# BitNet stage with stationary weights and 256 moving tokens, and another order of weight tiles in the MLP stage

## The chip, the cores and the metric

The kernel runs on all eight cores of one Trainium2 chip. Each core computes one of the eight sequences of the batch (2048 tokens of 1024 features) with its own copy of the weights, and no core talks to another. The time is in microseconds of device time of the slowest core. A row of the profile names the engine (PE is TensorE's matmul, PEld its weight load, DVE VectorE, ACT ScalarE, POOL GpSimd, SP SyncE), the line of the kernel, and the tiles as written<-read.

## The reference

One transformer layer and then a BitNet feed-forward layer, each inside a residual and a final normalisation. The BitNet part, which the change rewrites, is this:

```
def _weight_quant(w):
    scale = 1.0 / jnp.clip(jnp.mean(jnp.abs(w)), 1e-05)
    return jnp.clip(jnp.round(w * scale), -1.0, 1.0) / scale      # ternary
def _act_quant(x):                                                # one scale for each token
    scale = 127.0 / jnp.clip(jnp.max(jnp.abs(x), axis=-1, keepdims=True), 1e-05)
    return jnp.clip(jnp.round(x * scale), -128.0, 127.0) / scale
def _bitlinear(x, w):
    return jnp.einsum('bsi,oi->bso', _act_quant(x), _weight_quant(w))
x = _layernorm(x + attention_and_mlp(x))       # attention with RoPE, 16 heads, causal; MLP 1024 -> 4096 -> 1024, gelu
gate = jax.nn.silu(_bitlinear(x, w_gate)); up = _bitlinear(x, w_up)   # 1024 -> 4096
x = _layernorm(x + _bitlinear(gate * up, w_down))                     # 4096 -> 1024
```

The inner activations, 4096 features for each token, need their own maximum for each token before they are rounded.

## The kernel before

The five engine programs are written out by hand, and semaphores order them. The stages follow each other: projections (to some 250 us of the profile), attention with the output projection (to 586 us), the MLP (to 1080 us) and the BitNet stage.

**MLP stage.** Four chunks of 512 tokens. For a chunk TensorE computes 32 inner tiles (`c_up`, L648), then for each of four token tiles of 128 the down projection of 64 matmuls (L718), opened by two bias matmuls (L707) into one of two PSUM tiles `p_mlp`. Token tile t takes the PSUM tile that VectorE's evacuation `c_evac(t - 2)` has given back with its last instruction (L1054, semaphore `c_q`). VectorE has a second job here: it turns the 96 tiles of the three BitNet weight matrices into ternary fp8 (`c_ternary`, three instructions, L1022, L1023 and L1026); SP loads each tile into one of three buffers and POOL stores it back. One list, `c_order`, says in which order evacuations, weight tiles and the chunk loads of SP come:

```
for _c in range(4):
    c_order += [("wq", next(_w)) for _ in range((11, 19, 19, 19)[_c])]
    if _c < 3:
        c_order.append(("tr", _c + 1))
    for _t in range(4 * _c, 4 * _c + 4):
        if _c < 3:
            c_order += [("wq", next(_w)) for _ in range(2)]
        c_order.append(("evac", _t))
```

W1 comes in eight loads; the last two are issued while the first chunk already runs. Each load has its own semaphore `w1_ld`, awaited at every fourth inner tile.

**BitNet stage.** 16 token tiles of 128. The tokens are stationary: for each of eight output pieces of 512 columns, `d_gate_up` does eight gate and eight up matmuls (L741) with the transposed quantised x tile as weights (bf16) and 512 columns of fp8 weights moving. ScalarE applies silu with the token's scale (L1295), VectorE multiplies by up and its scale (L1085), takes the maximum of each two pieces (L1090), and one tile later quantises the whole row in four parts (`d_quant`, L1105 and L1108). TensorE transposes each part of 1024 in eight transposes (`d_trh`, L434), ScalarE copies it (`d_hqt`, L1267), and `d_down` does 64 matmuls (L754) for a token tile. VectorE adds the residual (L1117), computes statistics, POOL the inverse root, VectorE the norm (L1128), and POOL stores. `d_trx` transposes the x tile of a later token tile. TensorE's order for a token tile t is gate and up of t with the first two parts of t - 1 transposed between them, then `d_down` of t - 1 with the other transposes between its quarters.

## Time and profile before

| | us |
|---|---|
| three runs | 1801.30, 1806.67, 1800.69 (median 1801.3) |
| the profiled execution | 1800.24 |
| span of its slowest core (core 1) | 1798.7 |
| spans of cores 0 to 7 | 1781.4, 1798.7, 1785.0, 1797.3, 1786.1, 1793.5, 1785.7, 1795.2 |
| TensorE busy | 1654.0 (92%) |
| VectorE busy | 1048.2 (58%) |
| ScalarE busy | 693.9 (39%) |

The profiled execution is 1.5 us longer than its span. Busy shares are averages over stages with different limits; a busy TensorE is a busy queue of pipelined matmuls, so that the pace is to be read from the distance of two starts. In the span from 1200 us to 1700 us TensorE is busy all the time at a granted clock of 1.00, VectorE 41 to 51% of it.

### The profile page before, as it was taken

To read this page: it belongs to the slowest core of one execution; us is meant where nothing else is said; L and a number is where in the kernel's file an instruction comes from. 1 tells how busy PE (TensorE), PEld (TensorE's weight loads), DVE (VectorE), ACT (ScalarE), POOL (GpSimd) and SP (SyncE) were. 2 spreads that over 40 slices of the span, in tenths; PEclk is the share of its full clock that TensorE was granted. 3 is DMA by queue.
4 is the path that set the end of the run, shared out by engine and by line. 5 is a ranking of instruction groups with operands and counts; after the bars stand their busy time and mean duration, and the time that the engine had idled before them with its cause. 6 is when DMAs were issued, how large, how long until landed. Compare 5 with 4: busy or idle time off the path is not lost.

```text
span 1798.7 us, 29956 instructions; the slowest of 8 cores (1781.4 to 1798.7 us)
## 1 busy us (share of the span) xinstructions
PE 1654.0 (92%) x10156; PEld 782.5 (44%) x10156; DVE 1048.2 (58%) x1702; ACT 693.9 (39%) x916; POOL 227.9 (13%) x339
## 2 busy tenths in 40 slices
PE   4788988888888996999999998999999999999997
PEld 2333433344444442444444443444444444444443
DVE  5657755666544666778878754444444444444443
ACT  3446756789999232340311302222222222222221
POOL 2000014322222111111222210000000000000000
PEclk9899989999999997999999999999999999999999
DMA  9759677554567589686685773000000000011000
GB/s 188 172 149 250 212 188 176 170 165 162 175 159 183 180 232 317 208 275 216 200 247 182 227 273 147 1 30 30 30 30 30 30 30 30 31 39 38 24 24 36
DMA packets 82166, 246.73 MB, mean 137 GB/s; under 512 B 10713, under 2 KB 27225, under 8 KB 79074
## 3 DMA queue, kind: packets, MB, share of 16 engines
q1 hardware_dynamic: 61874, 163.01, 29.5%
q0 software_dynamic: 14384, 58.73, 12.7%
q10 hardware_dynamic: 5760, 23.07, 3.8%
q8 instruction: 86, 1.41, 0.3%
q14 instruction: 62, 0.51, 0.1%
HBM read 216.44 MB, written 53.50 MB: 150 GB/s over the span
## 4 chain that ended last, share of the span: by engine, by line
PE 63%; DVE 14%; DMA 9%; issue 7%; ACT 5%; SPq 1%; DVEq 1%; POOL 0%; ACTq 0%; POOLq 0%
PE p_d L754 12%; PE p_g L741 12%; PE p_u L741 12%; PE p_h L648 7%; PE p_mlp L718 6%; ACT b_pt L1209 4%; PE p_ac L555 3%; PE p_st L528 3%; DMA c_wst<-wgt 3%; PE p_trd L434 2%; DMA scr_b<-a_bhml 2%; DVE a_tr L844 1%; DMA a_wst<-wgt 1%; PE p_mi L598 1%; PE p_hj L478 1%
## 5 line engine op out<-in xcount | busy, mean ns | idle before, releaser
L1209 ACT ACTIVATE b_pt<-p_st,a_bneg 128x1024 bf16<-128x1024 f32 (+1 forms) x288 | 286.2, 1072 | 48.6 <-PE p_st L528 46.0
L1085 DVE SCALAR_TENSOR_TENSOR d_h<-p_u,g_dcu,d_sg 128x512 f32<-128x512 f32 x128 | 95.9, 750 | 326.4 <-PE p_u L741 325.8
L741 PE MATMUL p_g<-d_wg,d_xqt 128*128 128x512 fp8e4 x1024 | 243.4, 381 | 5.7 <-DVE d_h L1085 4.4
L741 PE MATMUL p_u<-d_wu,d_xqt 128*128 128x512 fp8e4 x1024 | 242.1, 379 | 0.0
L754 PE MATMUL p_d<-d_wd,d_hqt 128*128 128x512 fp8e4 x1024 | 231.1, 379 | 0.9 <-ACT d_hqt L1267 0.9
L648 PE MATMUL p_h<-c_xn2t,c_w1b 128*128 128x512 bf16 x1024 | 225.6, 381 | 1.5 <-DVE g_wcol L1015 1.5
L718 PE MATMUL p_mlp<-c_w2b,c_h1t 128*128 128x512 bf16 x1024 | 226.1, 382 | 0.0
L1295 ACT ACTIVATE d_sg<-p_g,g_dcg 128x512 f32<-128x512 f32 x128 | 87.9, 687 | 315.0 <-PE p_g L741 314.9
L1241 ACT ACTIVATE c_h1t<-p_h,c_cols 128x512 bf16<-128x512 f32 x128 | 88.0, 687 | 287.1 <-PE p_h L648 282.9
L718 PEld LDWEIGHTS p_mlp<-c_w2b,c_h1t 128*128 128x128 bf16 x1024 | 100.8, 98 | 122.6 <-issue 3.6
L648 PEld LDWEIGHTS p_h<-c_xn2t,c_w1b 128*128 128x128 bf16 x1024 | 100.3, 98 | 122.2 <-issue 4.1
L741 PEld LDWEIGHTS p_u<-d_wu,d_xqt 128*128 128x128 bf16 x1024 | 100.3, 98 | 121.3 <-issue 0.8
L741 PEld LDWEIGHTS p_g<-d_wg,d_xqt 128*128 128x128 bf16 x1024 | 99.1, 98 | 120.4 <-issue 7.7
L754 PEld LDWEIGHTS p_d<-d_wd,d_hqt 128*128 128x128 bf16 x1024 | 98.2, 98 | 110.8 <-issue 1.1
L555 PE MATMUL p_ac<-a_KV,b_pt 128*128 128x65 bf16 x2176 | 123.4, 196 | 15.3 <-DVE b_an L906 12.6
L460 PE MATMUL p_hj<-a_xnt,a_wqkv 128*128 128x512 bf16 x512 | 122.3, 396 | 10.9 <-ACT a_KV L1176 6.4
L1267 ACT ACTIVATE d_hqt<-p_trd 128x1024 bf16<-128x1024 bf16 x64 | 65.4, 1024 | 171.4 <-PE p_trd L434 171.4
L528 PE MATMUL p_st<-b_qt,a_KV 64*128 64x512 bf16 (+3 forms) x640 | 111.2, 357 | 22.0 <-ACT b_pt L1209 18.4
L555 PEld LDWEIGHTS p_ac<-a_KV,b_pt 128*128 128x128 bf16 x2176 | 85.5, 98 | 81.3 <-issue 81.3
L1545 POOL TENSOR_TENSOR b_pt<-b_pt,a_mask 128x256 bf16<-128x256 bf16 (+1 forms) x96 | 83.1, 868 | 196.6 <-ACT b_pt L1209 192.9
L844 DVE SCALAR_TENSOR_TENSOR a_tr<-p_hj,c_cols,a_cs 128x1024 f32<-128x1024 f32 x64 | 79.9, 1281 | 31.7 <-PE p_hj L460 24.6
L1022 DVE TENSOR_SCALAR c_wst<-c_wst,g_wcol 128x1024 f32<-128x1024 f32 x96 | 72.2, 752 | 35.8 <-DMA c_wst<-wgt 19.5
(146 smaller groups left out, 1666.4 us busy)
## 6 DMA issues: line engine op xcount, KB each, us to landing
a_wst<-wgt SPq DMA_DIRECT2D x32, 512.0 KB, 5.0
a_wst<-wut SPq DMA_DIRECT2D x32, 512.0 KB, 5.5
c_wst<-wgt SPq DMA_DIRECT2D x32, 512.0 KB, 7.0
c_wst<-wut SPq DMA_DIRECT2D x32, 512.0 KB, 5.2
c_wst<-wdt SPq DMA_DIRECT2D x32, 512.0 KB, 5.0
scr_w<-c_wq POOLq DMA_DIRECT2D x96, 128.0 KB, 5.2
c_wmc<-wdt ACTq DMA_DIRECT2D x20, 512.0 KB, 7.4
b_xt<-x SPq DMA_DIRECT2D x16, 512.0 KB, 4.7
```

The costliest lines, as they stand in the source:

```text
L460: mm = pe.matmul(p[:], s_wqkv[:, w0:w0 + 128], s_xnt[c % 2][:, k * 512:(k + 1) * 512], start=(k == 0), stop=(k == 7), skip_group_check=True)
L528: mm = pe.matmul(p[:, s0:s0 + 512 - q0], s_kv[side * 64:(side + 1) * 64, hp * KVW + kt * 128:hp * KVW + (kt + 1) * 128], s_qt[side * 64:(s ...
L555: mm = pe.matmul(p_ac[side][:, qb * 128:qb * 128 + 65], s_pt[n % 4][:, s0:s0 + 128], s_kv[:, v0:v0 + 65], start=(kt == 0 and qb == 0), sto ...
L648: mm = pe.matmul(p_h[n % 4][:], s_w1b[:, w0:w0 + 128], s_xn2t[:].rearrange("p (q k n) -> p q k n", q=4, k=8)[:, :, k, :], start=(k == 0), ...
L718: mm = pe.matmul(p_mlp[t % 2][:, h2 * 512:(h2 + 1) * 512], s_h1t[:, ic * 512 + qs * 128:ic * 512 + (qs + 1) * 128], s_w2b[:, ic * DM + h2 ...
L741: mm = pe.matmul(p[n % 2][:], s_xqt[t % 2][:, k * 128:(k + 1) * 128], w8[:, k * INNER + oc * 512:k * INNER + (oc + 1) * 512], start=(k == ...
L754: mm = pe.matmul(p_d[:, h2 * 512:(h2 + 1) * 512], s_hqt[t % 2][:, k * 128:(k + 1) * 128], s_wd8[:, k * DM + h2 * 512:k * DM + (h2 + 1) * 512],
L844: v.scalar_tensor_tensor(s_tr[half][:].rearrange("p (a n) -> p a n", a=2), src, s_bqk[:, 2 * u + half:2 * u + half + 1], cs[:, 512 - 512 * ...
L1085: v.scalar_tensor_tensor(h[:, oc * 512:(oc + 1) * 512], p_u[n % 2][:], s_dcu[:, t:t + 1], s_sg[n % 2][:], ALU.mult, ALU.mult).then_inc(d_h, 1)
L1209: a.activation(s_pt[n % 4][:].rearrange("p (s q) -> p s q", s=2)[:, :, lo:512], p_st[n % 2][:].rearrange("p (s q) -> p s q", s=2)[:, :, lo ...
L1241: a.activation(s_h1t[:, ic * 512:(ic + 1) * 512], p_h[n % 4][:], AF.Gelu, bias=s_b1c[:, ic:ic + 1]).then_inc(c_gel, 1)
L1295: a.activation(s_sg[n % 2][:], p_g[n % 2][:], AF.Silu, scale=s_dcg[:, t:t + 1]).then_inc(d_s, 1)
```

## The change

In the BitNet stage the tokens are worked in 8 chunks of 256 and the roles of `d_gate_up` are exchanged: 128 columns of fp8 weights are stationary, the transposed x of 256 tokens moves. A pair (i, 16 for each chunk) fills one gate bank and one up bank with two output tiles of 128 features by 256 tokens, in 32 matmuls of 256 columns. Gate, up and the inner activations then stand with features on partitions and tokens in columns, as the down projection wants them, so that `d_trh`, its copies and `s_hq` go. The scales of a token now belong to columns: for each chunk VectorE builds two diagonal 128x128 f32 tiles of the scales (`d_diag`), TensorE multiplies ones by them (`d_row`, f32, 256 columns), and ScalarE copies the row, alike in all partitions, to SBUF; one row for the gate's scale (D) and one for the quantising factor (F). VectorE multiplies gate in PSUM by the row (`d_scale_g`), ScalarE does the silu, VectorE multiplies by up (`d_mul_u`). The maximum over features is taken by reductions over every 256th element (`d_max_of`), then two f32 matmuls against an identity transpose the 128x256 partial maxima (`d_max`) and VectorE reduces them. Quantising (`d_quant`) takes three instructions instead of two. The down projection is done in four quarters (token tile, half of the output) of 32 matmuls, and y with its statistics in halves. The evacuation of the last MLP token tile is cut in three and put behind the first pairs. In the MLP stage the list has 5, 21, 22 and 20 weight tiles, and the last two loads of W1 share a semaphore. The SP queue asks for x tiles ahead of residual tiles.

Old bodies that the kernel above prints are left out of the diff.

```diff
...
-    s_hq = [sb(f"d_hq{i}", [128, INNER], BF16, stD) for i in range(2)]
-    s_hqt = [sb(f"d_hqt{i}", [128, INNER], BF16, stD) for i in range(2)]
...
+    s_hqt = [sb(f"d_hqt{i}", [128, 32 * 256], BF16, stD) for i in range(2)]
+    s_fr = sb("d_fr", [128, 256], F32, stD)
...
+    s_dia = sb("d_dia", [128, 256], F32, stD)
...
-    s_h = [sb(f"d_h{i}", [128, INNER], F32, stD) for i in range(2)]
+    s_h = sb("d_h", [128, 32 * 256], F32, stD)
...
-    p_trd = [p_tr0, ps("p_trd1", [128, 1024], BF16, stD)]
-    p_d = ps("p_d", [128, 1024], F32, stD)
+    p_rw = ps("p_rw", [128, 512], F32, stD)
+    p_d = [ps(f"p_d{i}", [128, 512], F32, stD) for i in range(2)]
...
-    w1_ld = [sem(f"w1_ld{i}") for i in range(8)]; w2_ld = [sem(f"w2_ld{i}") for i in range(4)]
+    w1_ld = [sem(f"w1_ld{i}") for i in range(7)]; w2_ld = [sem(f"w2_ld{i}") for i in range(4)]
...
-        c_order += [("wq", next(_w)) for _ in range((11, 19, 19, 19)[_c])]
+        c_order += [("wq", next(_w)) for _ in range((5, 21, 22, 20)[_c])]
...
+    NCH, NPR = 8, 16
+    d_rows = [("D", 0), ("D", 1)]
+    for _c in range(NCH):
+        d_rows.append(("F", _c))
+        if _c + 2 < NCH:
+            d_rows.append(("D", _c + 2))
+    d_rno = {row: i for i, row in enumerate(d_rows)}
...
+        def d_x(t):
             pe.wait_ge(dq_ld[t % 2], 16 * (t // 2 + 1))
-            transpose8(d_bank(("x", t)), s_xq[t % 2]).then_inc(d_tp, 1)
+            if t:
+                pe.wait_ge(d_tc, t)
+            transpose8(p_trd, s_xq[t % 2]).then_inc(d_tp, 1)
+        def d_row(row):
+            i = d_rno[row]
+            pe.wait_ge(d_dg, i + 1)
+            if i:
+                pe.wait_ge(d_rc, i)
+            pe.matmul(p_rw[:, 256:512], s_onesf[:], s_dia[:], start=True, stop=True,
+                      skip_group_check=True).then_inc(d_rm, 1)
+        def d_max(c):
+            pe.wait_ge(d_mx, c + 1)
+            pe.wait_ge(d_rc, d_rno[("F", c)])
+            if c == 0:
+                pe.wait_ge(c_xt, 64)
+            for tt in range(2):
+                ts = slice(tt * 128, (tt + 1) * 128)
+                mm = pe.matmul(p_rw[:, ts], s_mx[0][:, ts], s_identd[:], start=True, stop=True,
+                               skip_group_check=True)
+            mm.then_inc(d_mt, 1)
...
-                pe.wait_ge(w1_ld[ic // 4], 16)
+                pe.wait_ge(w1_ld[min(ic // 4, 6)], 16 if ic < 24 else 32)
...
-                    if t == 15 and ic == 16:
-                        d_trx(0)
+                    if t == 15 and ic in (16, 24):
+                        d_x((ic - 16) // 8)
...
+        def d_gate_up(c, i):
+            n = NPR * c + i
+            if i == 0:
+                pe.wait_ge(d_tc, 2 * c + 2)
+            for p, w8, ld, done, free in ((p_g, s_wg8, g8_ld, d_g, d_s), (p_u, s_wu8, u8_ld, d_u, d_h)):
+                if n >= 2:
+                    pe.wait_ge(free, n - 1)
+                if n == 0:
+                    pe.wait_ge(ld, 128)
+                for half in range(2):
+                    for k in range(8):
+                        w0 = k * INNER + (2 * i + half) * 128
+                        mm = pe.matmul(p[n % 2][:, half * 256:(half + 1) * 256], w8[:, w0:w0 + 128],
+                                       s_xqt[c % 2][:, k * 256:(k + 1) * 256],
+                                       start=(k == 0), stop=(k == 7), skip_group_check=True)
                 mm.then_inc(done, 1)
...
+        def d_down(c, q, lo, hi):
+            m, tt, h2 = 4 * c + q, q // 2, q % 2
+            if lo == 0 and m >= 2:
+                pe.wait_ge(e_y, m - 1)
+            for j in range(lo, hi):
+                if q == 0 and j % 4 == 0:
+                    pe.wait_ge(d_q, 8 * c + j // 4 + 1)
+                if m == 0 and j % 16 == 0:
+                    pe.wait_ge(d8_ld[j // 16], 32)
+                mm = pe.matmul(p_d[m % 2][:], s_hqt[c % 2][:, j * 256 + tt * 128:j * 256 + (tt + 1) * 128],
+                               s_wd8[:, j * DM + h2 * 512:j * DM + (h2 + 1) * 512],
+                               start=(j == 0), stop=(j == 31), skip_group_check=True)
+            if hi == 32:
                 mm.then_inc(d_dn, 1)
...
         pe.wait_ge(c_q, 15)
...
+        d_row(("D", 0))
+        for c in range(NCH + 1):
+            if c < NCH:
+                for i in range(NPR):
+                    d_gate_up(c, i)
+                    if c + 1 < NCH and i in (5, 9):
+                        d_x(2 * c + 2 + (i - 5) // 4)
+                    if c + 1 < NCH and i == 12:
+                        d_row(("D", c + 1))
+                    if c == 1 and i == 0:
+                        d_max(0)
+                    if c == 1 and i == 1:
+                        d_row(("F", 0))
+            if c == 1:
                 pe.wait_ge(c_q, 16)
...
+            if c:
+                for q in range(4):
+                    if c < NCH and q < 2:
+                        cut = (20, 8)[q]
+                        d_down(c - 1, q, 0, cut)
+                        if q:
+                            d_row(("F", c))
+                        else:
+                            d_max(c)
+                        d_down(c - 1, q, cut, 32)
+                    else:
+                        d_down(c - 1, q, 0, 32)
...
-            x, ty = s_x01[t % 2], s_tiny
+            c_evac_sum(t)
+            c_evac_max(t)
+            c_evac_quant(t)
+        def c_evac_sum(t):
+            x = s_x01[t % 2]
...
-            elif kind == "evac":
+            elif kind == "evac" and i < 15:
                 c_evac(i)
...
-        def d_h_of(t, oc):
-            n = 8 * t + oc
+        def d_diag(row, cols):
+            i = d_rno[row]
+            v.wait_ge(*((d_rm, i) if i else (q_st[2], 16 * 24)))
+            dv.inc(v.tensor_scalar(s_dia[:, 0:128], s_ident[:], cols[:, 0:1], None, ALU.mult))
+            dv.inc(v.tensor_scalar(s_dia[:, 128:256], s_ident[:], cols[:, 1:2], None, ALU.mult))
+            v.wait_ge(dv.sem, dv.n)
+            v.drain().then_inc(d_dg, 1)
+        def two(ap):
+            return ap[:].rearrange("p (a n) -> p a n", a=2)
+        def d_scale_g(c, i):
+            n = NPR * c + i
+            if i == 0:
+                v.wait_ge(d_rc, d_rno[("D", c)] + 1)
+            v.wait_ge(d_g, n + 1)
+            v.tensor_mul(two(p_g[n % 2]), two(p_g[n % 2]),
+                         s_dcr[c % 2][:].unsqueeze(1).to_broadcast([128, 2, 256])).then_inc(d_gs, 1)
+        def d_mul_u(c, i):
+            n = NPR * c + i
             v.wait_ge(d_u, n + 1)
             v.wait_ge(d_s, n + 1)
...
+            if c:
+                v.wait_ge(d_q, 8 * (c - 1) + i // 2 + 1)
+            v.tensor_mul(s_h[:, i * 512:(i + 1) * 512], p_u[n % 2][:], s_sg[n % 2][:]).then_inc(d_h, 1)
+        def d_max_of(c, lo, hi):
+            v.wait_ge(d_h, NPR * c + hi)
+            if lo == 0 and c:
+                v.wait_ge(d_mt, c)
+            chained(v.tensor_reduce(s_mx[1 if lo else 0][:],
+                                    s_h[:, lo * 512:hi * 512].rearrange("p (j n) -> p n j", n=256),
+                                    AX.X, ALU.max, apply_absolute_value=True))
+            if lo:
+                r = v.tensor_max(s_mx[0][:], s_mx[0][:], s_mx[1][:])
+                if hi == NPR:
+                    r.then_inc(d_mx, 1)
+                else:
+                    chained(r)
+        def d_scale_h(c):
+            ty, cs = s_tiny, slice(2 * c, 2 * c + 2)
+            v.wait_ge(d_mt, c + 1)
+            chained(v.tensor_reduce(ty[:, 0:2], p_rw[:, 0:256].rearrange("p (a n) -> p a n", a=2),
+                                    AX.X, ALU.max))
+            chained(v.tensor_mul(ty[:, 0:2], ty[:, 0:2], s_dcu[:, cs]))
+            chained(v.tensor_scalar(ty[:, 2:4], ty[:, 0:2], 1e-5, None, ALU.max))
+            dv.inc(v.tensor_scalar(s_cbd[:, cs], ty[:, 2:4], 1.0 / 127.0, s_wcol[:, 0:1], ALU.mult, ALU.mult))
+            chained(v.reciprocal(ty[:, 4:6], ty[:, 2:4]))
+            chained(v.tensor_scalar(ty[:, 4:6], ty[:, 4:6], 127.0, None, ALU.mult))
+            chained(v.tensor_mul(ty[:, 6:8], ty[:, 4:6], s_dcu[:, cs]))
+            d_diag(("F", c), ty[:, 6:8])
+        def d_quant(c, g):
+            hs = s_h[:, g * 1024:(g + 1) * 1024]
+            if g == 0:
+                v.wait_ge(d_rc, d_rno[("F", c)] + 1)
+            chained(v.tensor_mul(hs.rearrange("p (a n) -> p a n", a=4), hs.rearrange("p (a n) -> p a n", a=4),
+                                 s_fr[:].unsqueeze(1).to_broadcast([128, 4, 256])))
+            chained(v.tensor_scalar(hs, hs, MAGIC, None, ALU.add))
+            if c >= 2 and g == 0:
+                v.wait_ge(d_dn, 4 * (c - 1))
+            v.tensor_scalar(s_hqt[c % 2][:, g * 1024:(g + 1) * 1024], hs, MAGIC, None,
                             ALU.subtract).then_inc(d_q, 1)
...
+        def d_y(c, q):
+            m, t, h2 = 4 * c + q, 2 * c + q // 2, q % 2
+            y, hs = s_y[t % 2], slice(h2 * 512, (h2 + 1) * 512)
+            v.wait_ge(d_dn, m + 1)
+            if h2 == 0:
+                v.wait_ge(dx_ld[t % 2], 16 * (t // 2 + 1))
+                if t >= 2:
+                    v.wait_ge(o_st[t % 2], 16 * (t // 2))
+            v.scalar_tensor_tensor(y[:, hs], p_d[m % 2][:], s_cbd[:, t:t + 1], s_x2t[t % 2][:, hs],
                                    ALU.mult, ALU.add).then_inc(e_y, 1)
...
+            v.wait_ge(e_y, m + 1)
+            chained(v.bn_stats(s_bn[:, 6 * h2:6 * h2 + 6], y[:, hs]))
+            if h2:
+                chained(v.bn_aggr(s_mv[:, 0:2], s_bn[:]))
+                v.tensor_scalar(s_mv[:, 1:2], s_mv[:, 1:2], LNEPS, None, ALU.add).then_inc(e_v, 1)
         def d_norm(t):
             y = s_y[t % 2]
...
                             ALU.subtract, ALU.mult).then_inc(e_n, 1)
             v.wait_ge(e_n, t + 1)
...
+        d_diag(("D", 0), s_dcg[:, 0:2])
+        for c in range(NCH):
+            for i in range(NPR):
+                d_scale_g(c, i)
+                if c == 1:
+                    if i == 0:
+                        d_scale_h(0)
+                    if i % 2 == 0:
+                        d_quant(0, i // 2)
+                elif c:
+                    if i == 0:
+                        d_y(c - 2, 3)
+                    if i < 3:
+                        d_quant(c - 1, 5 + i)
+                    if i == 3:
+                        d_norm(2 * c - 3)
+                d_mul_u(c, i)
+                if c == 0 and i in (1, 3, 5):
+                    (c_evac_sum, c_evac_max, c_evac_quant)[i // 2](15)
+                if i in (3, 7, 11, 14, 15):
+                    d_max_of(c, {3: 0, 7: 4, 11: 8, 14: 12, 15: 15}[i], i + 1)
+                if c + 1 < NCH and i == 10:
+                    d_diag(("D", c + 1), s_dcg[:, 2 * c + 2:2 * c + 4])
+            if c:
+                d_scale_h(c)
+                d_quant(c, 0)
+                d_y(c - 1, 0)
+                d_quant(c, 1)
+                d_y(c - 1, 1)
+                d_quant(c, 2)
+                d_norm(2 * c - 2)
+                d_y(c - 1, 2)
+                d_quant(c, 3)
+                d_quant(c, 4)
+        d_y(NCH - 2, 3)
+        d_quant(NCH - 1, 5)
+        d_norm(2 * NCH - 3)
+        d_quant(NCH - 1, 6)
+        d_quant(NCH - 1, 7)
         for q in range(4):
...
+            d_y(NCH - 1, q)
+            if q % 2:
+                d_norm(2 * NCH - 2 + q // 2)
...
+                        in_=scr_w8[1][:, ks].bitcast(BF16)).then_inc(u8_ld, 16)
+        def d_ev_x(t):
+            c, tt = t // 2, t % 2
+            a.wait_ge(d_tp, t + 1)
+            if c >= 2:
+                a.wait_ge(d_u, NPR * (c - 1))
+            a.activation(s_xqt[c % 2][:].rearrange("p (k n) -> p k n", n=256)[:, :, tt * 128:(tt + 1) * 128],
+                         p_trd[:].rearrange("p (k n) -> p k n", n=128), AF.Copy).then_inc(d_tc, 1)
+        def d_ev_row(row):
+            i = d_rno[row]
+            a.wait_ge(d_rm, i + 1)
+            if row == ("F", 0):
+                a.wait_ge(xq_st, 16 * 16)
+            a.activation(s_dcr[row[1] % 2][:] if row[0] == "D" else s_fr[:], p_rw[:, 256:512],
+                         AF.Copy).then_inc(d_rc, 1)
+        d_ev_x(0)
+        d_ev_x(1)
...
+                        in_=scr_w8[2][:, ks].bitcast(BF16)).then_inc(d8_ld[i // 2], 16)
+        d_ev_row(("D", 0))
+        for c in range(NCH):
+            for i in range(NPR):
+                n = NPR * c + i
+                a.wait_ge(d_gs, n + 1)
                 if n >= 2:
                     a.wait_ge(d_h, n - 1)
...
+                a.activation(s_sg[n % 2][:], p_g[n % 2][:], AF.Silu).then_inc(d_s, 1)
+                if c + 1 < NCH and i in (5, 9):
+                    d_ev_x(2 * c + 2 + (i - 5) // 4)
+                if c + 1 < NCH and i == 12:
+                    d_ev_row(("D", c + 1))
+                if c == 1 and i == 0:
+                    d_ev_row(("F", 0))
+            if c:
+                d_ev_row(("F", c))
...
-        d_load_xq(0)
-        d_load_xq(1)
+        sp.dma_start(out=s_identd[:], in_=identd_in).then_inc(c_xt, 16)
+        for t in range(4):
+            d_load_xq(t)
         sp.wait_ge(c_w2, 16)
         sp.wait_ge(xq_st, 16 * 16)
         for i in range(2):
             sp.wait_ge(x2_st[i], 16 * 8)
         d_load_x2(0)
         d_load_x2(1)
...
+        for c in range(NCH):
+            for t in (2 * c + 4, 2 * c + 5):
+                if t < NT:
+                    d_load_xq(t)
+            for t in (2 * c, 2 * c + 1):
+                if t >= 2:
+                    d_load_x2(t)
         for i in range(2):
             sp.wait_ge(o_st[i], 16 * 8)
...
-            g.dma_start(out=s_w1b[:, cs], in_=w1_in[:, cs]).then_inc(w1_ld[i], 16)
+            g.dma_start(out=s_w1b[:, cs], in_=w1_in[:, cs]).then_inc(w1_ld[min(i, 6)], 16)
```

## Rows read from the trace of the kernel before

**Rows 1.** Groups of TensorE's instructions, BitNet stage: count | busy us, mean ns | idle before, releaser.
```profile
L741 PE MATMUL p_g<-d_wg,d_xqt 128*128 128x512 fp8e4 x1024 | 243.4, 381 | 5.7 <-DVE d_h L1085 4.4 <-ACT d_xqt L1267 1.4
...
L754 PE MATMUL p_d<-d_wd,d_hqt 128*128 128x512 fp8e4 x1024 | 231.1, 379 | 0.9 <-ACT d_hqt L1267 0.9
...
L434 PE MATMUL p_trd<-c_ident,d_hq 128*128 128x128 bf16 x512 | 38.9, 219 | 0.0
```

**Rows 2.** Waits in the MLP stage: total us, times, longest.
```profile
PE p_mlp L707 <- DVE c_xqc L1054: 19.7, 3, 17.3
```

**Rows 3.** Timeline of TensorE, MLP stage: start, length, count, idle before.
```profile
642.80 19.16 PE L648 MATMUL p_h<-c_xn2t,c_w1b 128*128 128x512 bf16 x88
...
676.48 13.98 PE L718 MATMUL p_mlp<-c_w2b,c_h1t 128*128 128x512 bf16 x64
707.79 1.01 PE L707 MATMUL p_mlp<-c_b2r,c_one 128*128 128x512 bf16 x2 [17.34 <-DVE c_xqc L1054]
708.60 16.27 PE L718 MATMUL p_mlp<-c_w2b,c_h1t 128*128 128x512 bf16 x64
```

**Rows 4.** Timeline of VectorE, MLP stage.
```profile
673.68 0.69 DVE L1026 TENSOR_SCALAR c_wq<-c_wst 128x1024 fp8e4<-128x1024 f32 x1 [0.17 <-DVE c_wst L1023]
...
697.77 1.22 DVE L1033 TENSOR_TENSOR c_x<-c_x,p_mlp 128x1024 f32<-128x1024 f32 x1
...
707.82 0.75 DVE L1022 TENSOR_SCALAR c_wst<-c_wst,g_wcol 128x1024 f32<-128x1024 f32 x1 [0.18 <-DVE c_xqc L1054]
...
712.60 1.21 DVE L1033 TENSOR_TENSOR c_x<-c_x,p_mlp 128x1024 f32<-128x1024 f32 x1
...
752.53 0.75 DVE L1022 TENSOR_SCALAR c_wst<-c_wst,g_wcol 128x1024 f32<-128x1024 f32 x1 [0.18 <-DVE c_xqc L1054]
...
813.92 1.21 DVE L1033 TENSOR_TENSOR c_x<-c_x,p_mlp 128x1024 f32<-128x1024 f32 x1
```

**Rows 5.** Timeline of POOL's queue, the two last loads of W1.
```profile
634.42 1.10 POOL L1532 DMA_DIRECT2D c_w1b<-w  x2
```

**Rows 6.** These two loads on core 1, issue to landing.
```profile
DMA to landing us min/median/max: 9.6/12.6/15.5
```

**Rows 7.** The same two loads on core 3.
```profile
DMA to landing us min/median/max: 13.8/16.7/19.6
```

**Rows 8.** Timeline of TensorE, BitNet stage.
```profile
1191.96 0.61 PE L434 MATMUL p_trd<-c_ident,d_hq 128*128 128x128 bf16 x8
1192.41 3.62 PE L754 MATMUL p_d<-d_wd,d_hqt 128*128 128x512 fp8e4 x16
1195.86 0.61 PE L434 MATMUL p_trd<-c_ident,d_hq 128*128 128x128 bf16 x8
```

**Rows 9.** Timeline of TensorE, attention stage.
```profile
399.97 0.42 PE L555 MATMUL p_ac<-a_KV,b_pt 128*128 128x65 bf16 x8
400.23 0.39 PE L616 MATMUL p_tb<-c_ident,b_an 128*128 128x128 bf16 x4
```

**Rows 10.** Timeline of TensorE, the f32 matmul of the weight sums.
```profile
591.56 0.28 PE L682 MATMUL p_ac<-c_wac,c_onesf 128*128 128x2 f32 x2
```

**Rows 11.** Groups of VectorE's instructions by shape.
```profile
L1085 DVE SCALAR_TENSOR_TENSOR d_h<-p_u,g_dcu,d_sg 128x512 f32<-128x512 f32 x128 | 95.9, 750 | 326.4 <-PE p_u L741 325.8 <-DVE c_xqc L1054 0.2
...
L1090 DVE TENSOR_REDUCE g_hm<-d_h 128x1 f32<-128x1024 f32 x64 | 78.1, 1220 | 6.6
...
L1105 DVE TENSOR_SCALAR d_h<-d_h,g_tiny 128x1024 f32<-128x1024 f32 x64 | 47.6, 744 | 0.1
...
L941 DVE TENSOR_TENSOR b_xt<-b_xt,b_x 128x1024 f32<-128x1024 f32 x16 | 19.5, 1219 | 1.7 <-DVEq L969 1.5
...
L918 DVE TENSOR_TENSOR b_x<-p_mi,b_xt 128x512 f32<-128x512 f32 x28 | 19.3, 690 | 36.2 <-PE p_mi L598 33.5 <-DVEq L969 2.6
...
L1097 DVE TENSOR_SCALAR g_tiny<-g_tiny 128x1 f32<-128x1 f32 x16 | 2.5, 154 | 1.7
```

**Rows 12.** Silu on ScalarE.
```profile
L1295 ACT ACTIVATE d_sg<-p_g,g_dcg 128x512 f32<-128x512 f32 x128 | 87.9, 687 | 315.0 <-PE p_g L741 314.9
```

185 lines of the change are left out of this document (23 added, 162 removed).

## The prediction

> **What bounds the kernel now.** I read the groups of instructions by line first. In the BitNet stage TensorE is the bound: the gate, up and down matmuls and the transposes of the quantised inner activations stand there with idle times of 5.7 us, 0.9 us and nothing in front of them, all at the stage's start and end [rows 1]. So there a gain has to come from TensorE's own stream, and VectorE counts only where its order makes TensorE wait. In the MLP stage the waits tell the other half: TensorE waits 19.7 us in three places for VectorE's last quantising instruction of a token tile [rows 2]. The timeline has 17.34 us of it in one place, ahead of token tile 2; then the clock is down for a while: 64 matmuls take 16.27 us there and 13.98 us elsewhere [rows 3]. VectorE's timeline says why. The evacuation of token tile 0 starts at 697.8, though its matmuls ended near 676.0, since thirteen ternary weight tiles stand ahead of it in VectorE's order, which come at the pace of their DMAs [rows 4].
>
> **MLP stage.** The new order puts 5, 21, 22 and 20 weight tiles ahead of the four chunks' evacuations, where 11, 19, 19 and 19 stood; the two tiles ahead of each evacuation of the first three chunks stay. Sizes from [rows 4]: an evacuation takes 10.05 us and ends in the increment that TensorE wants, two tiles take 4.78 us, so evacuation to evacuation is 14.8 to 14.9 us, against 14.24 us of TensorE for a token tile. With their DMA waits 21 tiles took 61.4 us, of which 50.6 is work (21 x 2.41).
> So seven tiles stand ahead of evacuation 0; the seventh was over at 674.4 [rows 4], before tile 0's matmuls end, so evacuation 0 starts at once. The stall of 17.34 goes, with 2.7 for the slow clock behind it (16.27 - 13.98, and 0.4 at the bias), and so do the other two of 2.35 in all: **-22.4**.
> Added: (a) TensorE comes earlier by some 20 us and VectorE has two more tiles ahead of evacuation 4. Evacuation 3 then ends 11.9 us after its TensorE tile; 23 tiles with the same 10.8 us of DMA waits are 66.2 us, and 9.9 to the increment: 88.0, against 55.25 + 28.48 = 83.7 us until TensorE asks. That is 4.3; less 0.4 for a tile loaded meanwhile, 3.9. (b) One tile later it is 1.5, as VectorE is slower per tile by 0.6 and has the partial sum of the down weights to add. (c) In the third chunk 24 tiles stand where 21 did: 2.3, and 0.7 on the tile behind. (d) The semaphores of the last two loads of W1 become one, so inner chunk 24 waits for both. It starts at 642.80 + 3 x 1.73 = 648.0 [rows 3]. The loads are issued at 634.42 and 635.0 [rows 5], and the slower lands 15.5 us later, at 650.5 [rows 6]: 2.5 us on the slowest core. On core 3 it takes 19.6 us [rows 7] and costs 4.1 more; that core's span was 1.4 shorter and may become the slowest; I add 1.5 for it. Sum (a) to (d): 3.9 + 1.5 + 3.0 + 4.0 = 12.4. MLP stage: **-10.0**; without DMA waits (a) and (c) go, -17; with waits twice as long -3.
>
> **BitNet stage, TensorE's stream.** Gone are 64 groups of eight transposes of the inner activations. Start to start a group takes 0.45 us (1191.96 to 1192.41) [rows 8]: **-28.5**. 2048 matmuls of 512 columns become 4096 of 256. 16 of 512 take 3.45 us, 215.6 ns each; eight of 128 columns, each with a weight load of its own, 0.445 us, 55.6 ns [rows 8]. The line through both gives 109 ns for 256 columns: 446.5 against 441.6 us, **+4.9**. In attention, matmuls of 65 columns with their own weights go at 0.26 / 8 = 33 ns [rows 9], so a load of 128 columns hides under 107 ns of streaming. The fp8 type of the stationary side has no row; bounds are 107.8 (half of 215.6, +0) and 115 ns (+29). The down matmuls stay 1024 of 512.
> New are f32 matmuls: 16 rows (128x128 ones against a 256-column diagonal) and 8 pairs that transpose the maxima. The one f32 matmul in the trace has two passes, 0.28 us with its latency and 0.07 us a pass [rows 10], for 2 columns. With 0.07 for a pass and 0.417 ns a column (the slope above) a row costs 0.35 us and a pair 0.49; with two slots a column 0.57 and 0.71. 16 and 8 of them are 9.5 to 14.8; the middle with what the surrounding loads hide: **+11**, bounds 8 and 28 (passes that cost little more than bf16 ones; twice the dearer price, if f32 weight loads stand uncovered). The FP8 and Floating Point Precision page of the Trainium skill ("TensorE Precision Notes") has four passes for true FP32; the trace's two records would each hold two, a row would be 0.57 us, and the sum would end 3 us higher.
>
> **BitNet stage, VectorE's order.** Prices [rows 11]: scale of gate in PSUM, 512 f32, 0.75 (bound: 0.69 as the two-tensor add); multiply by up 0.69; reduction 1.06 ns an element, so four pairs 2.3, three 1.8; quantising 1024 elements is 1.22 + 0.74 + 0.70 with 0.12 of chaining, 2.8; y of 512 with its statistics 1.6 or 2.1; norm 0.8; scales and diagonal, ten small dependent ones of 0.15 and their gaps, 2.7. Silu is 0.69 on ScalarE [rows 12]. A chunk of 256 tokens is 23 + 11 + 22.4 + 7.4 + 1.6 + 3.5 = 69 us, under TensorE's 55.8 + 27.6 + 2.5 = 86. What counts is bursts. TensorE has two banks for gate and two for up: pair n+2 waits for the silu and the product of pair n. A pair is 3.49 us of TensorE.
> A usual boundary, from the end of a chunk's gate/up: the maxima are ready at 3.6, TensorE takes them at 4.3 (20 down matmuls), the row comes at 9.2, VectorE quantises from 10.5. Five quantising steps, three y and a norm end at 30.6; down ends at 28.8. Then pair 0 holds y and a quantising step (product at 37.2, wanted 37.5), pairs 1 and 2 one step each: 0.70 + 2.8 + 0.62 = 4.1 us against 3.49, stalls 0.4 and 0.6, and pair 3 with norm and reduction 0.6: 1.6 x 6 = **+9.5**, bounds 0 and 20 (a step of 2.6 or 3.1 us).
> Chunk 1 does chunk 0's eight quantising steps among its own pairs with no down phase to hide them. Pair 0 waits for scale and row (product at 12.5, wanted at 9.95: 2.6), six later pairs lose 0.5 to 0.9, and the maxima come 2.5 late: **+8.5**.
> Last chunk: after down(6) only three quantising steps are left to do, behind y, while down(7) waits at its 20th, 24th and 28th block: 2.5 + 2.7 + 1.9 = **+7**.
> Start: the evacuation of token tile 15 is cut into three behind pairs 1, 3 and 5, TensorE loses about 3 for it instead of 5.7 [rows 1]: **-2.7**; down's wait for its first copy goes, **-0.9**; half the last y and one of two statistics, **-1.1**.
> ScalarE loses its 64 copies and gains 16 short ones, far from its limit. The SP queue asks for x tiles ahead of residual tiles; each lands a chunk before its use. Neither moves the end.
> BitNet stage: -28.5 - 2.7 - 0.9 - 1.1 + 4.9 + 11 + 9.5 + 8.5 + 7 = **+7.7**.
>
> **Sum.** -10.0 + 7.7 = -2.3 on the profiled execution's 1800.2 us: 1797.9. The median shown is 1.1 above that execution, so 1799; the opposite errors are unequal (more of my added stalls can shrink to nothing than can double), so I give 1798.
>
> **Rivals.** *Bursts absorbed* (0.38): VectorE's steps overlap a little more than priced, boundaries cost 2, chunk 1 5, the tail 5, f32 9, the DMA waits of the MLP stage fall: -15 there and -28.5 - 4.7 + 4.9 + 9 + 12 = -7.3 here, 1778. For it: each boundary stall is a difference of 0.3 to 0.6 us a pair. Against it: chunk 1 has 64 us of VectorE in 58 of TensorE.
> *Reductions slow* (0.17), on the other side: the new maxima read every 256th element. If the stride costs time, at double price a chunk's reductions take 20 us instead of 10, the last ones delay the maxima past 4.3 (+1.9) and the one behind pair 3 adds 2.3: 4.5 x 6 + 10 + 2 = 39 more, 1837. It passes zero gain at about 1.06 of the price, and slower by 0.3% at 1.2. For it: no row reads so. Against it: nothing but that.
> *Weight loads not hidden* (0.05): in a row of 109 ns each ns more is 4.1 us; slower from 2 ns on; if 8 ns of each load stayed exposed, the time would be 1831. [rows 9] speak against it. TensorE: Matmul & The Clock Gate in the Trainium skill ("Back-to-back issue gap") has pairs of load and matmul at 81 ns for 128 columns; with that 27 ns on top 256 columns would take 134 ns and the kernel 1900 us. The 55.6 ns of [rows 8] disagrees.
> *As summed* (0.40): 1788 to 1808.
>
> **Numbers.** A kernel like this can be told from no change from about 0.3% (5.4 us). Range 1776 to 1816: it takes in the absorbed case and the summed one with its upper bounds for f32 and boundaries, and leaves out most of the slow reductions and the weight loads. Faster: the absorbed case, 0.38, and 0.05 of the summed one, 0.43. Slower: the two slow rivals, 0.22, and 0.05 of the summed one, 0.27. Same: the other 0.30 of it.
>
> **What the new profile would show.** The wait ahead of token tile 2 gone, small ones ahead of tiles 6, 7 and 10; a short wait for W1 at inner chunk 24; eight matmuls of 256 columns in 0.87 us; f32 rows of 0.35 to 0.57 us; idle TensorE behind VectorE's product in chunk 1, about 1.6 us at each later boundary, three waits of 2 to 3 us in the last down. Wrong would be: a strided reduction of four pairs far from 2.3 us, quantising far from 2.8, a pitch over 111 ns, or DMA waits that shift with the order.

## The result and the profile after

The changed kernel is slower by 2%: the ratio of its time to that of the kernel before is 1.020 (95% interval 1.018 to 1.023). The profiled execution took 1838.1 us, the one nearest to it 1834.4, against 1800.7 to 1806.7 before. Three of its five executions showed one die at a lower clock and are left out of the ratio, though its plain median of 1872.2 us counts them. The forecast of 1798 was too low by 40 us, and the time lies above its range of 1776 to 1816.

The busy times of core 2, the slowest, on the page of the changed kernel:

```profile
PE 1662.2 (91%) x11756; PEld 967.7 (53%) x11756; DVE 1262.3 (69%) x1926; ACT 621.2 (34%) x868; POOL 246.9 (13%) x339
...
L767 PE MATMUL p_g<-d_xqt,d_wg 128*128 128x256 bf16 x2048 | 249.0, 276 | 19.6 <-ACT d_sg L1400 19.5
...
L767 PE MATMUL p_u<-d_xqt,d_wu 128*128 128x256 bf16 x2048 | 248.1, 275 | 6.4 <-DVE d_h L1145 6.3
L781 PE MATMUL p_d<-d_wd,d_hqt 128*128 128x512 fp8e4 x1024 | 231.0, 387 | 6.3 <-DVE d_hqt L1184 6.3
```

VectorE went from 58% to 69%, and the gate matmuls, which stood there with 5.7 us of idle time [rows 1], have 19.6, nearly all behind silu. The time is best compared stage by stage and core by core. The MLP stage reaches from the first W1 matmul to the first gate matmul, the BitNet stage from there to the start of the last down matmul. Means of the eight cores, in us:

| | MLP stage | BitNet stage |
|---|---|---|
| before | 491.5 | 707.1 |
| after | 491.1 | 745.2 (742.9 to 748.9) |
| forecast | 481.5 | 715.9 (7.7, and 1.1 that belongs to the tail) |

So nothing was gained in the first stage and 38.1 us were lost in the second. TensorE's waits there, on core 2 (engine, waiting instruction, what ended the wait; sum, times, longest):

```profile
PE p_g L767 <- ACT d_sg L1400: 19.5, 9, 3.1
PE p_rw L656 <- DVE d_mx L1156: 11.9, 8, 3.9
PE p_d L781 <- DVE d_hqt L1184: 6.3, 3, 2.8
PE p_u L767 <- DVE d_h L1145: 6.3, 10, 2.7
```

They add up to 44 us; the forecast had 28 for the start, the boundaries, chunk 1 and the tail (3 + 9.5 + 8.5 + 7). VectorE's instructions in that stage, forms kept apart (busy us, mean ns of one, idle before), answer to [rows 11]:

```profile
L1152 DVE TENSOR_REDUCE d_mx<-d_h 128x256 f32<-128x2048 f32 x24 | 88.1, 3669 | 3.0 <-DVE d_h L1145 1.2 <-DVE g_tiny L1085 0.2
L1179 DVE TENSOR_TENSOR d_h<-d_h,d_fr 128x1024 f32<-128x1024 f32 x64 | 78.1, 1220 | 24.3 <-ACT d_fr L1381 22.8
...
L1152 DVE TENSOR_REDUCE d_mx<-d_h 128x256 f32<-128x1536 f32 x8 | 22.3, 2788 | 0.8
```

Here is the surprise. A reduction of four pairs, 2048 elements read 1 KB apart, takes 3.67 us and one of three pairs 2.79, where the forecast had 2.3 and 1.8. The next two views show it at work in a usual chunk. VectorE around pair 3:

```profile
1346.47 0.69 DVE L1136 TENSOR_TENSOR p_g<-p_g,d_dcr 128x512 f32<-128x512 f32 x1
...
1350.40 0.69 DVE L1136 TENSOR_TENSOR p_g<-p_g,d_dcr 128x512 f32<-128x512 f32 x1
...
1354.33 0.69 DVE L1136 TENSOR_TENSOR p_g<-p_g,d_dcr 128x512 f32<-128x512 f32 x1
1354.92 0.81 DVE L1206 TENSOR_SCALAR d_y<-d_y,g_mv 128x1024 f32<-128x1024 f32 x1
1356.04 0.69 DVE L1145 TENSOR_TENSOR d_h<-p_u,d_sg 128x512 f32<-128x512 f32 x1 [0.31 <-ACT d_sg L1400]
1356.90 3.67 DVE L1152 TENSOR_REDUCE d_mx<-d_h 128x256 f32<-128x2048 f32 x1 [0.17 <-DVE d_h L1145]
1360.75 0.70 DVE L1136 TENSOR_TENSOR p_g<-p_g,d_dcr 128x512 f32<-128x512 f32 x1 [0.17 <-DVE d_mx L1152]
```

TensorE over this chunk, the start of the next and pair 3 of the one after it, and its two longest waits of chunks 0 and 1:

```profile
1102.28 3.57 PE L767 MATMUL p_g<-d_xqt,d_wg 128*128 128x256 bf16 x16 [3.11 <-ACT d_sg L1400]
...
1221.51 1.19 PE L656 MATMUL p_rw<-d_identd,d_mx 128*128 128x128 f32 x4 [3.94 <-DVE d_mx L1156]
...
1354.56 1.91 PE L767 MATMUL p_u<-d_xqt,d_wu 128*128 128x256 bf16 x16 [0.19 <-DVE d_h L1145]
...
1362.34 1.91 PE L767 MATMUL p_g<-d_xqt,d_wg 128*128 128x256 bf16 x16 [1.94 <-ACT d_sg L1400]
...
1403.52 0.68 PE L656 MATMUL p_rw<-d_identd,d_mx 128*128 128x128 f32 x4 [0.89 <-DVE d_mx L1156]
...
1443.85 1.91 PE L767 MATMUL p_u<-d_xqt,d_wu 128*128 128x256 bf16 x16 [0.19 <-DVE d_h L1145]
...
1541.25 3.20 PE L767 MATMUL p_g<-d_xqt,d_wg 128*128 128x256 bf16 x16 [1.94 <-ACT d_sg L1400]
```

Read them together. From scale to scale a pair with a quantising step takes VectorE 3.93 us (1346.47, 1350.40, 1354.33), while TensorE makes a pair in 3.49. So VectorE comes to pair 3 late. There it starts the reduction, and the next gate cannot be scaled before 1360.75; silu and with it TensorE wait 1.94 us. The last maxima are 0.89 late as well. A chunk lasts 89.3 us (1354.56 to 1443.85), 3.0 of it these waits; the forecast had 1.6. In chunk 0 the pieces of evacuation 15 stand in the same place and the wait is 3.11, after which 16 matmuls take 3.36 us instead of 1.75: the granted clock had gone from 2.4 to 1.2 GHz. Two chunks after the usual one shown, the same wait of 1.94 us was followed by the slow clock too (3.20 us instead of 1.91 at 1541.25); on the eight cores that happened behind 4 of 40 such waits. The forecast counted no slow clock behind new stalls.

TensorE's own stream came out as priced. The gate matmuls and the f32 row ahead of them:

```profile
1077.17 0.59 PE L645 MATMUL p_rw<-d_dia,c_onesf 128*128 128x256 f32 x2
1077.60 1.91 PE L767 MATMUL p_g<-d_xqt,d_wg 128*128 128x256 bf16 x16
1079.35 0.82 PE L767 MATMUL p_u<-d_xqt,d_wu 128*128 128x256 bf16 x6
```

Start to start, 16 matmuls of 256 columns take 1.75 us, 109 ns each, and a row 0.43.

In the MLP stage the wait ahead of token tile 2 is gone, and others came (core 2):

```profile
PE p_mlp L733 <- DVE c_xqc L1093: 9.5, 2, 4.8
PE p_h L674 <- DMA c_w1b<-w: 3.7, 1, 3.7
...
PE p_trd L443 <- DMA d_xq<-scr_xq: 0.8, 1, 0.8
```

### The profile page after: what moved, and what is told of

It reads as the page before. It is cut to its first block, busy times and chain, and to the rows that moved or that the text cites. A ratio compares the mean times of both kernels' runs of the same rounds, so it can differ in the third digit from the quotient of the medians.

```text
span 1836.5 us, 33640 instructions; the slowest of 8 cores (1822.4 to 1836.5 us)
## 1 busy us (share of the span) xinstructions
PE 1662.2 (91%) x11756; PEld 967.7 (53%) x11756; DVE 1262.3 (69%) x1926; ACT 621.2 (34%) x868; POOL 246.9 (13%) x339
## 4 chain that ended last, share of the span: by engine, by line
PE 44%; DVE 28%; DMA 10%; issue 10%; ACT 6%; SPq 1%; DVEq 1%; POOL 1%; ACTq 0%; POOLq 0%
PE p_d L781 9%; PE p_g L767 7%; PE p_u L767 6%; PE p_h L674 5%; PE p_mlp L744 4%; ACT b_pt L1313 4%; DVE d_mx L1152 4%; PE p_ac L564 3%; PE p_st L537 2%; DVE p_g L1136 2%; DVE d_h L1179 2%; PE p_hj L469 2%; DVE c_wst L1050 2%; DVE c_wst L1051 2%; DVE d_h L1145 2%
## 5 line engine op out<-in xcount | busy, mean ns | idle before, releaser
L767 PE MATMUL p_g<-d_xqt,d_wg 128*128 128x256 bf16 x2048 | 249.0, 276 | 19.6 <-ACT d_sg L1400 19.5
L1400 ACT ACTIVATE d_sg<-p_g 128x512 f32<-128x512 f32 x128 | 76.4, 597 | 531.2 <-DVE p_g L1136 531.2
L767 PE MATMUL p_u<-d_xqt,d_wu 128*128 128x256 bf16 x2048 | 248.1, 275 | 6.4 <-DVE d_h L1145 6.3
L767 PEld LDWEIGHTS p_g<-d_xqt,d_wg 128*128 128x128 fp8e4 x2048 | 201.2, 99 | 48.8 <-issue 21.6
L767 PEld LDWEIGHTS p_u<-d_xqt,d_wu 128*128 128x128 fp8e4 x2048 | 201.3, 99 | 34.5 <-issue 9.4
L1145 DVE TENSOR_TENSOR d_h<-p_u,d_sg 128x512 f32<-128x512 f32 x128 | 88.4, 691 | 97.2 <-ACT d_sg L1400 69.9
L537 PE MATMUL p_st<-b_qt,a_KV 64*128 64x512 bf16 (+3 forms) x640 | 111.5, 358 | 21.5 <-ACT b_pt L1313 17.9
L1152 DVE TENSOR_REDUCE d_mx<-d_h 128x256 f32<-128x2048 f32 (+2 forms) x40 | 115.9, 2898 | 5.0 <-DVE d_h L1145 1.7
L1700 POOL TENSOR_TENSOR g_mv<-g_mv,g_negh 128x1 f32<-128x1 f32 x16 | 26.5, 1656 | 601.4 <-DVE g_mv L1201 601.4
L1136 DVE TENSOR_TENSOR p_g<-p_g,d_dcr 128x512 f32<-128x512 f32 x128 | 88.9, 694 | 20.8 <-ACT d_dcr L1381 8.3
```

The source lines that it names most:

```text
L537: mm = pe.matmul(p[:, s0:s0 + 512 - q0], s_kv[side * 64:(side + 1) * 64, hp * KVW + kt * 128:hp * KVW + (kt + 1) * 128], s_qt[side * 64:(s ...
L767: mm = pe.matmul(p[n % 2][:, half * 256:(half + 1) * 256], w8[:, w0:w0 + 128], s_xqt[c % 2][:, k * 256:(k + 1) * 256], start=(k == 0), sto ...
L1136: v.tensor_mul(two(p_g[n % 2]), two(p_g[n % 2]), s_dcr[c % 2][:].unsqueeze(1).to_broadcast([128, 2, 256])).then_inc(d_gs, 1)
L1145: v.tensor_mul(s_h[:, i * 512:(i + 1) * 512], p_u[n % 2][:], s_sg[n % 2][:]).then_inc(d_h, 1)
L1152: chained(v.tensor_reduce(s_mx[1 if lo else 0][:], s_h[:, lo * 512:hi * 512].rearrange("p (j n) -> p n j", n=256), AX.X, ALU.max, apply_ab ...
```

## The experiments

Stage lengths are means of eight cores, read as above. The ratio is to the kernel before, run on the same chip.

**1. Adjacent elements.** The same reductions over the same number of elements, read next to each other; this leaves the maximum over the right elements out.

```
- s_h[:, lo * 512:hi * 512].rearrange("p (j n) -> p n j", n=256)
+ s_h[:, lo * 512:hi * 512].rearrange("p (n j) -> p n j", n=256)
```

> The changed kernel, with each reduction of the products taken over adjacent elements instead of elements 1 KB apart: same element counts, same outputs, same places in VectorE's order. It leaves out the maximum over the right elements, so its quantising scales are not those of the reference. Theory 1 (the far stride is what made a reduction of four pairs 3.67 us): four pairs take 2.2 to 2.4 us, three pairs 1.7 to 1.8, TensorE's waits in the BitNet stage fall from about 44 us to 15 to 25, and the stage from about 745 us to 710 to 725; the time comes to 1800 to 1815. Theory 2 (the price has nothing to do with the stride, for example it follows from many short outputs): four pairs stay at 3.6 us or so and the time at 1838. Theory 3 (the extra quantising instruction and the bursts at the boundaries make the excess): the reductions get cheaper, but the stage stays within 8 us of 745.

```profile
L1152 DVE TENSOR_REDUCE d_mx<-d_h 128x256 f32<-128x2048 f32 x24 | 54.9, 2286 | 3.0 <-DVE d_h L1145 1.2 <-DVE g_tiny L1085 0.2
```

Four pairs take 2.29 us now. BitNet stage 716.2 us, 29.0 less; waits 23.0 on core 2 instead of 44; ratio 1.011 (1.001 to 1.020). The price of the strided read accounts for 29 of the 38 us lost, and at the forecast's own price the stage comes within 0.3 us of the forecast's sum (715.9). Theory 1 holds here.

**2. Running maximum.** The same maxima without a long strided reduction: ScalarE writes the absolute values of a pair, VectorE's `d_run_max` takes their maximum with 512 running ones, and `d_last_max` is a reduction of 512 elements for pairs 14 and 15.

```
- if i in (3, 7, 11, 14, 15):
-     d_max_of(c, {3: 0, 7: 4, 11: 8, 14: 12, 15: 15}[i], i + 1)
+ if 1 <= i < 15:
+     d_run_max(c, i - 1)
+ if i >= 14:
+     d_last_max(c, i)
...
+ a.activation(s_sg[(n - 1) % 2][:], s_h[:, (i - 1) * 512:i * 512], AF.Abs).then_inc(a_sq, 1)
...
+ ab = s_sg[(NPR * c + i) % 2]
+ v.tensor_max(s_mxw[:], ab[:], s_mxw[:] if i else ab[:]).then_inc(a_rope, 1)
```

> The changed kernel, with the five large reductions of a chunk replaced: ScalarE takes the absolute value of each of the first 14 pairs (512 elements, about 0.6 us), VectorE keeps a running maximum (one contiguous maximum of 512 elements for each pair), and only pairs 14 and 15 go through a reduction of 512 elements. Same result. Theory 1 (long reductions hold TensorE up by standing in front of the next scaling of a gate): although VectorE has 14 instructions more for each chunk, no single one is over 1.3 us but the quantising ones, the waits for a gate behind pair 3, 7 and 11 (1.9 to 3.1 us each) go, and the stage comes to 705 to 722 us, the time to 1795 to 1815. Theory 3 (VectorE's sum of work is what counts, 64 to 66 us of 89 in a chunk): the work of a chunk stays within 2 us of what it was, so the stage stays at 740 to 750 and the time at 1830 to 1840.

The stage took 717.4 us. This run gives no ratio; its two fastest executions took 1811.5 and 1819.8 us. A kernel that computes the right maxima gets the same gain as the first experiment.

**3 and 4. The order of weight tiles, alone and with the shared semaphore**, put into the kernel before. Both have

```
- c_order += [("wq", next(_w)) for _ in range((11, 19, 19, 19)[_c])]
+ c_order += [("wq", next(_w)) for _ in range((5, 21, 22, 20)[_c])]
```

and for the fourth kernel

```
- pe.wait_ge(w1_ld[ic // 4], 16)
+ pe.wait_ge(w1_ld[min(ic // 4, 6)], 16 if ic < 24 else 32)
```

> The kernel before, with the order of the MLP weight tiles alone (5, 21, 22, 20 instead of 11, 19, 19, 19 tiles before the four groups of token tiles), W1's eight semaphores kept. Theory A (the predicted gain of the order is real, and the shared semaphore of the last two W1 parts took a part of it back): MLP stage 491.4 to 484 to 488 us, and no wait for W1 over 1.5 us. Theory B (the fuller later groups take the gain back by themselves, each new wait at token tiles 6 and 10 of 4.7 us costing another 2 to 3 us of half clock): 489 to 492 us, with the waits at tiles 6 and 10 as in the changed kernel.

> The kernel before with the tile order and the shared semaphore of the last two parts of W1, which is all that the change does to the MLP stage. Both theories: 491 us for the stage, as in the changed kernel, with a wait for W1 of 3.4 to 4.3 us and half clock behind it. Against the run with the order alone: Theory A 4 to 6 us more, Theory B 0 to 2 more. If it is not 491 here, what the BitNet stage reads and allocates changes the MLP stage too.

MLP stage 486.4 us with the order alone (ratio 1.001, 0.996 to 1.005) and 492.5 with the shared semaphore too (0.998, 0.995 to 1.001). MLP stage before: 491.5. So the order is worth 5.0 us, and one semaphore for two loads takes 6.1 back, as the first of the two theories had it. TensorE of the fourth kernel (core 2):

```profile
639.57 15.50 PE L648 MATMUL p_h<-c_xn2t,c_w1b 128*128 128x512 bf16 x64 [3.42 <-DMA c_w1b<-w]
```

Beside the wait of 3.42 us, the 64 matmuls behind it take 15.50 us, where 64 of the same size take 13.98 [rows 3]. The third kernel shows a large part of why the order gave 5 and not 14 (core 2):

```profile
793.35 1.01 PE L707 MATMUL p_mlp<-c_b2r,c_one 128*128 128x512 bf16 x2 [5.95 <-DVE c_xqc L1054]
794.16 15.14 PE L718 MATMUL p_mlp<-c_w2b,c_h1t 128*128 128x512 bf16 x64
...
912.54 1.01 PE L707 MATMUL p_mlp<-c_b2r,c_one 128*128 128x512 bf16 x2 [4.07 <-DVE c_xqc L1054]
913.35 15.28 PE L718 MATMUL p_mlp<-c_w2b,c_h1t 128*128 128x512 bf16 x64
```

Two waits, 10.0 us, for the 8.4 forecast, and behind each the bias pair takes 0.4 us more than the 0.59 of one without a stall, and the 64 matmuls 1.2 to 1.3 us more than the 13.98 of [rows 3]. The other part lies in the kernel before: its waits for token tiles are 19.7 us on core 1, from which the forecast was made, but 15.9 on core 2 and 18.5 in the mean of the eight cores.

**5. Rounding in one instruction.** VectorE adds and subtracts the constant in one instruction of two operations.

```
- chained(v.tensor_scalar(hs, hs, MAGIC, None, ALU.add))
- v.tensor_scalar(s_hqt[...], hs, MAGIC, None, ALU.subtract).then_inc(d_q, 1)
+ v.tensor_scalar(s_hqt[...], hs, MAGIC, MAGIC, ALU.add, ALU.subtract).then_inc(d_q, 1)
```

> The changed kernel, with the two rounding instructions of a quantising step (add the constant, subtract it, 0.69 us each for 1024 elements) made one instruction with both operations; the far reductions stay. VectorE has 8 instructions and about 5.6 us less in each chunk. Theory 1 (the reductions' price is nearly all of the excess): their stalls behind pairs 3, 7 and 11 stay, as no quantising stands near them in chunks 2 to 7; chunk 1 and the boundaries get a little, and the stage goes from 745 us to 735 to 741. Theory 3 (the third quantising instruction is a main cause): the stage comes to 715 to 725.

I expected 735 to 741 us and got 715.3 (ratio 1.003, 1.001 to 1.006), the value of the rival theory, although the reductions still take 3.67 us. VectorE at the start of a usual chunk shows why:

```profile
1323.40 0.69 DVE L1183 TENSOR_SCALAR d_hqt<-d_h 128x1024 bf16<-128x1024 f32 x1
1327.00 0.70 DVE L1136 TENSOR_TENSOR p_g<-p_g,d_dcr 128x512 f32<-128x512 f32 x1 [2.91 <-PE p_g L767]
```

VectorE is ahead here: it waits 2.91 us for the first gate. And a pair with a quantising step is 0.80 shorter, 3.13 us, under TensorE's 3.49. So no backlog meets the reduction at pair 3, and the wait of 1.94 is gone; of a usual chunk's waits only that for the last maxima stays (0.9). My sentence that no quantising stands near the reductions was wrong: three steps stand right ahead of the first.

**6 and 7. Combinations.** The running maximum with W1's semaphores apart (6), and with the one rounding as well (7).

> The running maximum with absolute values from ScalarE, and W1's last two parts on semaphores of their own. BitNet stage 717 us as measured with the running maximum, MLP stage 486 us as measured with the order alone; the profiled spans 5 to 7 us under those of the running maximum alone. Time 1797 to 1806, that is 0.997 to 1.003 of the kernel before.

> The previous kernel with the rounding in one instruction too. VectorE's work of a chunk falls by 5.6 us, most of it in chunk 1, where eight quantising steps stand between the gates, and at the boundaries. If what is left of the waits (about 20 us and some 8 us of half clock behind them) is VectorE's burst of work, the BitNet stage comes to 697 to 709 us and the time to 1780 to 1797, under the kernel before; if it is the chain maxima, weights of the maxima, factors, row (whose length the instruction does not change), it stays at 713 to 717.

Sixth: MLP 487.9, BitNet 716.9, ratio 1.002 (1.000 to 1.004). Seventh: 486.9 and 696.4, median 1784.8 us, ratio 0.989 (0.986 to 0.993): the change in this form beats the kernel before by 1.1%. TensorE in the seventh, from the first gate on:

```profile
PE p_d L782 <- DVE d_hqt L1193: 3.0, 2, 2.1
PE p_g L768 <- ACT d_sg L1413: 2.8, 2, 1.7
PE p_u L768 <- DVE d_h L1146: 1.9, 1, 1.9
...
PE p_rw L657 <- DVE d_mx L1166: 1.8, 2, 1.2
```

9.5 us of waits are left, and from 1300 to 1700 us TensorE has none.

**8. Prices.** Single instructions of VectorE, each waiting for the one before; nothing of the reference is computed.

> Single VectorE instructions, each waiting for the one before; it computes nothing of the reference. Maxima of absolute values, 256 outputs. Theory 1 (a far stride costs): at a stride of 1 KB the price of an element is 1.8 ns or so from some count per output on, between 2 (measured 0.69 us for 512) and 6 (2.79 us for 1536); adjacent elements cost 1.06 to 1.12 ns each; with the stride made 8, 16, 64, 256 or 512 bytes at 8 per output, 2048 elements take 2.3 us up to some stride and 3.7 us from there on. Theory 2 (a multiple of 1 KB is what costs, not the distance): a stride of 1040 bytes takes 2.3 us. The rounding of 1024 elements in one instruction of two operations: 0.7 us if it costs as one operation, 1.3 us if it costs as two.

Its timeline, core 2; r reads at a stride of 1 KB, p at 1040 bytes, c adjacent elements, and tt and fq are the maximum of 512 and the rounding of 1024 elements:

```profile
16.04 0.69 DVE L38 TENSOR_REDUCE r<-a 128x256 f32<-128x512 f32 x1
16.83 1.03 DVE L38 TENSOR_REDUCE r<-a 128x256 f32<-128x768 f32 x1
17.97 1.89 DVE L38 TENSOR_REDUCE r<-a 128x256 f32<-128x1024 f32 x1
19.96 2.74 DVE L38 TENSOR_REDUCE r<-a 128x256 f32<-128x1536 f32 x1
22.80 3.59 DVE L38 TENSOR_REDUCE r<-a 128x256 f32<-128x2048 f32 x1
26.50 3.70 DVE L38 TENSOR_REDUCE p<-a 128x256 f32<-128x2048 f32 x1
30.30 2.29 DVE L38 TENSOR_REDUCE c<-a 128x256 f32<-128x2048 f32 x1
32.69 2.29 DVE L38 TENSOR_REDUCE n<-a 128x256 f32<-128x2048 f32 x1
...
50.02 0.69 DVE L53 TENSOR_TENSOR tt<-a 128x512 f32<-128x512 f32 x1
50.82 0.69 DVE L55 TENSOR_SCALAR fq<-a 128x1024 bf16<-128x1024 f32 x1
```

The five n are 2048 elements at strides of 8, 16, 64, 256 and 512 bytes. The first takes 2.29 us; the next starts at 35.08, the third at 38.96, the fourth at 42.63, and with 0.1 between them the second took 3.8 us and the third 3.6. So it isn't the distance and isn't a multiple of 1 KB (p: 3.70): the step lies between 8 and 16 bytes. At 2 elements for each output a stride of 1 KB costs nothing (0.69 each way), at 3 little (1.03 us for 768, an estimated 0.2 over the price of adjacent ones), from 4 on 1.8 ns an element.

**9. Both single edits** (adjacent elements, one rounding).

> The changed kernel with both edits that were measured one by one: the reductions over adjacent elements (it leaves out the maximum over the right elements) and the rounding in one instruction. Alone they took the BitNet stage from 745.2 us to 716.2 and to 715.3. If the two causes add, the stage comes to 686 us. If they are two halves of one cause (VectorE is late at the first reduction of a chunk, and either edit alone takes the backlog away), it comes to 694 to 700 us, as with the running maximum and the one rounding (696.4), and no wait over 0.3 us is left in chunks 2 to 7.

| BitNet stage, us | two roundings | one rounding |
|---|---|---|
| strided reductions | 745.2 | 715.3 |
| adjacent elements | 716.2 | 696.5 |

Alone the edits save 29.0 and 29.9 us, together 48.7, not 58.9. They share a part, the backlog at pair 3, which either takes away, and on core 2 no wait is left in chunks 2 to 7. Ratio 0.995 (0.989 to 1.001). The traces tell where the savings lie. Means of the eight cores, in us less than the changed kernel. The stage is cut where each run of down matmuls begins:

| | first gate to first down matmul (chunks 0 and 1) | the six stretches from down to down | from down(6) on |
|---|---|---|---|
| adjacent elements | 8.8 | 17.9 | 2.3 |
| one rounding | 6.0 | 17.8 | 6.1 |
| both | 14.1 | 27.1 | 7.5 |

Of the 10.2 us by which the two single savings exceed the joint one, 8.6 lie in the six middle stretches, each of which holds one usual pair 3.

**10. One reduction in another place.** In chunks 2 to 7 the first one comes behind pair 5.

```
- if i in (3, 7, 11, 14, 15):
-     d_max_of(c, {3: 0, 7: 4, 11: 8, 14: 12, 15: 15}[i], i + 1)
+ first = 3 if c < 2 else 5
+ if i == first:
+     d_max_of(c, 0, 4)
+ if i in (7, 11, 14, 15):
+     d_max_of(c, {7: 4, 11: 8, 14: 12, 15: 15}[i], i + 1)
```

> The changed kernel with one reduction moved: in chunks 2 to 7 the one over pairs 0 to 3 comes behind pair 5 instead of behind pair 3, at the same price of 3.67 us. If the backlog of the quantising steps at pairs 0 to 2 and the norm at pair 3 is what makes that reduction hold TensorE up, the wait of 1.94 us a chunk goes or falls under 0.5, and the stage falls by 8 to 12 us to 733 to 737, the time to 1826 to 1830. If VectorE's sum of work is the limit, the wait reappears at pair 6 or 8 and the stage stays within 3 us of 745.

The stage took 735.2 us, 10.0 less at the same price of each reduction, 9.4 of it in the same six stretches. What is left of the 1.94 us a chunk (core 2) is more than the 0.5 that I had allowed:

```profile
1367.51 1.91 PE L767 MATMUL p_g<-d_xqt,d_wg 128*128 128x256 bf16 x16 [0.67 <-ACT d_sg L1403]
...
1455.87 1.91 PE L767 MATMUL p_g<-d_xqt,d_wg 128*128 128x256 bf16 x16 [0.99 <-ACT d_sg L1403]
```

So the place counts, not only the work. (The interval of the time's ratio, 1.023 with 1.013 to 1.033, is too wide to show it.)

**11 and 12. Other tile orders** on the seventh kernel: (5, 20, 20, 23) and (5, 19, 20, 24).

> The best kernel so far (running maximum, one rounding, W1 semaphores apart) with 5, 20, 20, 23 weight tiles instead of 5, 21, 22, 20. The waits for the quantised tile ahead of token tiles 6 and 10 (12.5 us in sum on core 2, 9.8 on core 1) fall by one tile's work, 2.9 us, and by two, 5.8 us, and the half clock behind them with it: MLP stage from 487 to 478 to 483 us if nothing takes their place; if the three tiles more in the last group make a wait ahead of token tile 14 or delay the weights of the gates, 485 to 490.

> The same with 5, 19, 20, 24 tiles: the wait at token tile 6 gone, that at tile 10 smaller by 5.8 us, MLP stage 476 to 482 us if nothing takes their place, and 485 to 493 if the last group is late: its four tiles more are 11.6 us of VectorE's time ahead of the weight loads for the gates.

MLP stage 486.0 and 485.3 us against 486.9: no gain beyond 2 us (ratios 0.994, 0.988 to 1.000, and 0.994, 0.989 to 0.998). On core 2 of the eleventh kernel the waits for the quantised tile fell from 12.5 to 3.7 us, and another took their place:

```profile
PE p_trd L444 <- DMA d_xq<-scr_xq: 8.2, 1, 8.2
PE p_mlp L734 <- DVE c_xqc L1094: 3.7, 3, 1.9
```

TensorE now waits for the load of an x tile that it transposes ahead of the first gate. What makes that load late was not tried.

## Why the prediction was wrong, step by step

- **The failed step: the price of a reduction.** "Reduction 1.06 ns an element, so four pairs 2.3, three 1.8" was taken from a reduction of adjacent elements [rows 11]. It measured 1.79 ns: 3.67 and 2.79 us. With the price put right by reading adjacent elements, the stage fell by 29.0 us to 716.2, where the forecast had 715.9. Without these 29 us the time would have been an estimated 1809, inside the range. How close the two stage sums lie is in part luck: with adjacent elements the six usual boundaries came some 5 us cheaper than forecast, chunk 1 came 2 dearer, and on core 2 the clock was slow behind chunk 1's last wait and in the last down, which the forecast did not count. The forecast had named this as *Reductions slow*, 39 us more and 1837 in all, for a price doubled (4.5 of it a chunk, though the two terms named, 1.9 and 2.3, make 4.2). That 1837 met the measured 1838 is luck as well: the price rose to 1.6 times the forecast's and cost 29, and the other 10 are those that the MLP stage did not give. "Against it: nothing but that" should have given it more than 0.17. The Trainium skill's Advanced Engine Details and Errata ("Memory Cachelines") has lines of 16 bytes in SBUF and a penalty where each access goes to another line. By that rule the rival was the likelier case. The runs agree on where the price rises: 2.29 us at 8 bytes, 3.8 at 16. They differ at 2 elements for each output, where 512 elements 1 KB apart took the 0.69 us of adjacent ones.
- **Usual boundary, 1.6 us:** 3.0 measured, and 0.74 with adjacent elements (0.19 and 0.55). So at its own price of the reduction the forecast was 0.9 too dear for a chunk; a pair with a quantising step takes 3.93 us of VectorE, not 4.1. *Bursts absorbed* was right in this term, by about 5 us over six chunks.
- **Chunk 0:** evacuation 15 and the first reduction hold TensorE up 3.11 us with 1.6 for the slow clock behind it on the first 16 matmuls, where the forecast had 3 in all.
- **Chunk 1 and tail, 8.5 and 7:** the eight waits of chunk 1 on core 2 sum to 15.1 us with strided reductions and 10.5 with adjacent elements. In the last down the three waits were 2.8, 2.6 and 0.9 for the forecast's 2.5, 2.7 and 1.9, and from the second on the granted clock was 0.50, which the forecast did not count.
- **TensorE's stream:** right. 109 ns for 256 columns, loads of fp8 weights hidden, f32 rows 0.43 us and pairs 0.52 (16 and 8 of them: 11.0, forecast 11). The Trainium skill's TensorE: Matmul & The Clock Gate ("Wait — 56ns, not 53.3ns?") gives N ÷ 2.4 GHz + 2.5 ns from one matmul to the next. That makes an estimate of 109.2 ns for 256 columns, and the trace agrees with its 109. The four passes for FP32 in the Trainium skill's FP8 and Floating Point Precision ("TensorE Precision Notes"), each of 256 columns at 2.4 GHz, make an estimate of 0.427 us for a row, and the measured 0.43 agrees. The forecast had made 0.57 of that rule, as it gave each column of a record two slots and added 0.07 us a record.
- **MLP stage, -10.0:** measured -0.3. The order gave 5.0 of the 14 forecast for it. The waits that it took away were 18.5 us in the mean of the eight cores, not core 1's 19.7; the new waits for token tiles were 10.5 in the mean (10.0 on core 2) instead of 8.4, each with some 1.6 us of slow clock behind it; and a wait of 1.7 (1.3 on core 2) for an x tile came up. With these 1.2, 2.1, 3.2 and 1.7 the 14 become an estimated 5.8. The shared semaphore cost 6.1 where 4.0 stood. The slow clock had been put on the gain's side (2.7 for the old stall), but on none of the stalls added.
- **Weight loads not hidden:** did not happen.

Of the 29 us, some 10 are there because VectorE was already late at pair 3. The forecast's 4.1 us a pair with a quantising step against 3.49 said so, and each reduction was priced there only by what it adds. Experiments 1, 5, 9 and 10 show about the same 10 us of loss going away by a cheaper reduction, a shorter quantising step, or another place.

What stays open: how the gains in chunks 0 and 1 and in the tail are divided between shorter waits and the clock behind them, and why 2 elements for each output pay nothing for the stride. What goes on inside VectorE between a stride of 8 and one of 16 bytes is not shown by a trace.

## What to carry to other kernels

Price each new instruction with its access pattern, not by its element count alone; where no row reads that way, take the dear end as a likely case. When one engine works in bursts beside the one that bounds, compare its time per step with the bound's step by step, and ask which long instruction it meets while it is late: moving or shortening either may give back the same microseconds, and only once. A stall that is removed and one that is added can both carry a slow clock behind them; count it for both, and don't merge the semaphores of two loads that are awaited one after the other.

## What the runs showed of the hardware

- A VectorE reduction of f32 reads 1.12 ns an element for adjacent elements (2048 in 2.29 us) and for a stride of 8 bytes, but 1.75 ns (3.59 us) at 1 KB, 1.81 at 1040 bytes and 1.85 at 16 bytes, each with 8 elements for an output. At 1 KB the dear price held from 4 elements for an output on (1.89 us for 1024); with 2 there was no difference (0.69 us for 512).
- A VectorE instruction of two operations (add, then subtract) took the 0.69 us of one with a single operation, for 1024 f32 elements (experiment 5 against the changed kernel).
- Behind waits of 3.4 to 6.0 us in the MLP stage the clock was at 1.2 GHz and cost TensorE another 1.5 to 1.7 us; behind the wait of 3.11 us in chunk 0 it cost 1.6 on the first 16 matmuls alone. Behind the 1.94 us of a usual chunk the 16 matmuls at 1362.34 took their usual 1.91 us, those at 1541.25 took 3.20: the clock fell behind 4 of the 40 such waits of the eight cores, and not behind a wait of 2.70 us at 1205.07.
- GpSimd multiplies 1024 f32 elements in 2.34 us (experiment 8), VectorE in 1.22.
